# Graph network on one core: leaky sums in PSUM, earlier exponential columns, one fetch of 16 block addresses, and ScalarE weighing part of the rows in the GAT passes

**Profiler page.** One profiled execution on the slowest core, in us unless ns is written; L12 is line 12 of the kernel. 1 busy time (PEld: TensorE's weight loads), 2 busy tenths in 40 slices (PEclk: granted clock), 3 DMA queues, 4 the chain that ended last, 5 costly groups with the idle time before them and its releaser, 6 DMA issues. The chain is left out here.

```text
span 9793.7 us, 88647 instructions
## 1 busy us (share of the span) xinstructions
PE 4773.7 (49%) x25719; PEld 4043.4 (41%) x25719; DVE 5058.2 (52%) x13699; ACT 1089.8 (11%) x3162; POOL 4900.7 (50%) x5168
## 2 busy tenths in 40 slices
PE   2333334444443465656356565754444475444445
PEld 1322223444442344444244444644444465444444
DVE  3222224555557466666466666545555554555556
ACT  2222221000000111111011111100000011000001
POOL 4556553555551555554455555145555503555551
PEclk7666666776776777777677777876766677776667
DMA  3333333444442233333233333444444444444443
GB/s 101 125 116 119 125 109 107 157 156 155 156 156 69 96 116 116 117 109 108 79 116 113 111 116 116 125 160 156 153 150 157 157 114 163 157 157 156 157 155 82
DMA packets 396998, 1264.72 MB, mean 129 GB/s; under 512 B 121980, under 2 KB 175798, under 8 KB 310134
## 3 DMA queue, kind: packets, MB, share of 16 engines
q1 hardware_dynamic: 191152, 762.76, 20.8%
q0 software_dynamic: 201328, 493.18, 17.0%
q10 hardware_dynamic: 4054, 3.24, 0.1%
HBM read 1085.24 MB, written 173.47 MB: 129 GB/s over the span
## 5 line engine op out<-in xcount | busy, mean ns | idle before, releaser
L739 POOL DMA_INDIRECT gathered_rows<-table_l,gather_index x4176 | 4058.5, 972 | 3598.9 <-DVE weighted_rows L1112 1480.0
L1265 PE MATMUL ps<-weighted_rows,onehot 128*128 128x136 f32 (+2 forms) x8320 | 1615.3, 357 | 2237.5 <-DVE acc L1122 1956.8
L1265 PEld LDWEIGHTS ps<-weighted_rows,onehot 128*128 128x128 f32 x8320 | 1415.5, 253 | 2409.0 <-DVE acc L1122 1591.0
L1232 PEld LDWEIGHTS ps<-dst_side,onehot_t 128*128 128x128 f32 x8320 | 1458.2, 256 | 404.8 <-issue 363.9
L1232 PE MATMUL ps<-dst_side,onehot_t 128*128 x8320 | 1516.1, 342 | 111.5 <-issue 80.7
L1122 DVE TENSOR_TENSOR acc<-acc,ps 128x136 f32 (+2 forms) x4160 | 1186.9, 285 | 108.7 <-PE ps L1265 7.2
L1031 DVE TENSOR_TENSOR products<-gathered_rows,ps 128x512 f32<-128x512 f32 x420 | 284.5, 677 | 1114.3 <-remote 1013.0
L739 POOL DMA_INDIRECT weights<-table_l,gather_index x612 | 581.4, 950 | 523.4 <-DVE weighted_rows L1112 351.6
L1023 DVE SCALAR_TENSOR_TENSOR products<-ps,products 128x512 f32<-128x512 f32 x416 | 281.9, 678 | 969.1 <-ACT products L970 853.4
L858 PE MATMUL ps<-gathered_rows,onehot 128*128 128x128 f32 x1664 | 325.5, 361 | 928.8 <-ACT gathered_rows L797 485.4
L821 DVE TENSOR_TENSOR acc<-acc,ps 128x128 f32 x832 | 238.6, 287 | 1013.9 <-remote 850.8
(11 more groups left out here) (294 smaller groups left out, 4997.3 us busy)
## 6 DMA issues: line engine op xcount, KB each, us to landing
onehot_t<-onehots_turned SPq DMA_DIRECT2D x260, 1024.0 KB
onehot<-onehots SPq DMA_DIRECT2D x260, 1024.0 KB
gathered_rows<-table_l,gather_index POOLq DMA_INDIRECT x4176
onehots<-onehot SPq DMA_DIRECT2D x52, 1024.0 KB
onehots_turned<-onehot_t SPq DMA_DIRECT2D x52, 1024.0 KB
table_l<-gathered_rows SPq DMA_DIRECT2D x50, 1024.0 KB, 4.4
segment_flags_sb<-segment_flags SPq DMA_DIRECT2D x1300, 8.2 KB
onehot<-type_mask_rows SPq DMA_DIRECT2D x50, 256.0 KB, 5.2
```

Source lines behind the costliest of these rows:

```text
L739: pool.indirect_dma_start(out=home(v, t // GC)[:, t % GC, :], out_offset=None, in_=table, in_offset=bass.IndirectOffsetOnAxis(ap=e.idx[:, ...
L1232: ins = nc.tensor.matmul(ps[:, BZ + k, g * P:(g + 1) * P], e.ohT[:, u, t * P:(t + 1) * P], kRows[:, bass.ds(bs[t % 8], D)], start=not gat, ...
L1265: ins = nc.tensor.matmul(ps[:, BP + n % 4, 256 * g:256 * g + PW], e.oh[:, u, t, :], exvT[:, t, :], start=True, stop=True)
```

**Old kernel.**

| | value |
|---|---|
| median of three runs | 9801.8 us |
| profiled execution, its own time | 9795.41 us |
| its span | 9793.7 us |
| granted TensorE clock, mean of the span | 0.72 |
| PE busy | 4773.7 us (49%) |
| DVE busy | 5058.2 us (52%) |
| ACT busy | 1089.8 us (11%) |
| POOL busy | 4900.7 us (50%) |

**Reference program.**

```python
def gatv2(x, src, dst, Wl, bl, Wr, br, att, bias, heads, out_ch):
    n = x.shape[0]
    xl = (x @ Wl + bl).reshape(n, heads, out_ch)
    xr = (x @ Wr + br).reshape(n, heads, out_ch)
    e = jax.nn.leaky_relu(xl[src] + xr[dst], NEG_SLOPE)      # 0.2
    score = jnp.einsum('ehc,hc->eh', e, att)
    smax = jax.ops.segment_max(score, dst, num_segments=n)
    ex = jnp.exp(score - smax[dst])
    denom = jax.ops.segment_sum(ex, dst, num_segments=n)
    alpha = ex / (denom[dst] + 1e-16)
    out = jax.ops.segment_sum(xl[src] * alpha[:, :, None], dst, num_segments=n)
    return out.reshape(n, heads * out_ch) + bias
...
x = gatv2(embed, src, dst, Wl1, bl1, Wr1, br1, att1, b1, 4, D // 4)
x = jax.nn.relu(x)
return gatv2(x, src, dst, Wl2, bl2, Wr2, br2, att2, b2, 1, D)
```

**Patch.** In the GAT passes the leaky sum is written back to its PSUM bank and not to the buffer `prod`; the multiplication by the attention vector reads it there, and TensorE waits for that multiplication before it fills the bank again. ScalarE makes the exponential columns of a group one slot earlier in its own order, before the first pair sums of the next group. VectorE loads the 16 block addresses of a slot (eight for the late sums, eight for the first ones) in one call at its start, in all five attention passes. ScalarE weighs the last chunk of four in pass 2, tile by tile and head by head, and the last two in pass 3, tile by tile; VectorE weighs the others.

```diff
+ACT_CHUNKS = {2: 1, 3: 2}
...
 def gather_rows(..., by_act=0):
...
-                    free.wait(pool, pass_no - free_before, J * (s - buffers) + t // GC + 1)
+                    j = t // GC
+                    free.wait(pool, pass_no - free_before, J * (s - buffers) + j + 1)
+                    if j >= J - by_act:
+                        e.act_weighed[pass_no].wait(pool, 0, by_act * (s - buffers) + j - (J - by_act) + 1)
...
+            def weigh_by_act(s, v):
+
+                e.excol_ready.wait(act, a_no, s + 1)
+                for j in range(by_dve, J):
+                    for g in range(GC):
+                        t = GC * j + g
+                        for h in range(H):
+                            ins = nc.scalar.activation(exvH[:, t, h, 0:hs], home(v, j)[:, g, vrow + h * hs:vrow + (h + 1) * hs],
+                                                       ACT.Copy, scale=exvH[:, t, h, hs:hs + 1])
+                    ins.then_inc(e.act_weighed[no].sem, 1)
+
             def slot(s, w, qw, cur=True, chain=True, weigh=True, ahead=True):
                 u, q = two(w, qw)
-                if weigh:
-                    exp_columns(s - 2)
                 if chain:
                     keep_scores(s - 1)
                 if cur:
                     keep_pair_sums(s, 1)
                     keep_column(s, u, q)
+                if weigh and by_act:
+                    weigh_by_act(s - 2, (w - 2) % buffers)
+                if cur:
                     keep_pair_sums(s, 2)
                 if chain:
                     open_scale(s - 1, 1 - u)
                     exps(s - 1)
                 if cur:
                     keep_pair_sums(s, 3)
-                    if ahead:
-                        keep_pair_sums(s + 1, 0)
+                if chain:
+                    exp_columns(s - 1)
+                if cur and ahead:
+                    keep_pair_sums(s + 1, 0)
...
-                    V.scalar_tensor_tensor(e.prod[:, k, :], ps[:, BZ + k, :], 0.2, e.prod[:, k, :], ALU.mult, ALU.max)\
+                    V.scalar_tensor_tensor(ps[:, BZ + k, :], ps[:, BZ + k, :], 0.2, e.prod[:, k, :], ALU.mult, ALU.max)\
...
-                    pr = e.prod[:, j % 2, :].rearrange("p (g d) -> p g d", d=D)
-                    V.tensor_tensor(pr, pr, att.unsqueeze(1).to_broadcast([P, GC, D]), ALU.mult).then_inc(e.att_step.sem, 1)
+                    pr, summed = (t.rearrange("p (g d) -> p g d", d=D) for t in (e.prod[:, j % 2, :], ps[:, BZ + j % 2, :]))
+                    V.tensor_tensor(pr, summed, att.unsqueeze(1).to_broadcast([P, GC, D]), ALU.mult).then_inc(e.att_step.sem, 1)
...
-                                bc(exE[:, GC * j:GC * (j + 1), :], hs), ALU.mult).then_inc(e.exv_ready.sem, 1)
+                                bc(exE[:, GC * j:GC * (j + 1), :], hs), ALU.mult).then_inc(e.exv_ready.sem, 1 if j < by_dve - 1 else 1 + by_act)
...
-                if late:
-                    bb = blocks_of(o, 8)
+                if late and weighs:
+                    both = blocks_of(o, 8, 16)
+                    bb, bp = both[0:8], both[8:16]
...
-                    for j in range(J):
+                    for j in range(by_dve):
                         weigh(p, vp, j)
...
                 if weighs:
-                    bp = blocks_of(p, 0)
                     rescale(p, w % 2, bp[0])
...
-                    e.prod_ready.wait(pe, a_no, c - 1)
+                    if gat:
+                        e.att_step.wait(pe, gat_no, c - 1)
+                    else:
+                        e.prod_ready.wait(pe, a_no, c - 1)
...
+                if n % 2 == 0 and n // 2 >= by_dve:
+                    e.act_weighed[no].wait(pe, 0, by_act * s + n // 2 - by_dve + 1)
```

More of the change, by code:

```diff
@@ L199, in build @@
         rows_weighed = Signal(sem("rows_weighed"), NCH)
+        act_weighed = {no: Signal(sem(f"rows_weighed_by_act_{no}"), 0) for no in ACT_CHUNKS}
         oh_here = [Signal(sem(f"onehot_here_{u}"), 16 * ((NG + 1 - u) // 2)) for u in range(2)]
@@ L246, in build @@
         env.rows_weighed, env.column_kept = rows_weighed, column_kept
+        env.act_weighed = act_weighed
         env.oht_made, env.oht_ready, env.onesF, env.p0_ready, env.p_ready = oht_made, oht_ready, onesF, p0_ready, p_ready
@@ L725, in static, with gather_rows @@
     return isinstance(s, int) and s < below
-def gather_rows(nc, e, block, pass_no, table, home, free, free_before, here, buffers, ways):
+def gather_rows(nc, e, block, pass_no, table, home, free, free_before, here, buffers, ways, by_act=0):
     @block.gpsimd
@@ L896, in attention_pass @@
     vrow = width - D
+    by_act = ACT_CHUNKS.get(no, 0)
+    by_dve = J - by_act
     spare = [e.wts[:, 1024 * j:1024 * (j + 1)] for j in range(3)] + [e.xlN.rearrange("p b d -> p (b d)")[:, 0:1024]]
@@ L914, in attention_pass @@
     with nc.Block() as block:
-        gather_rows(nc, e, block, no, table, home, e.exv_ready, 1, here, buffers, ways)
+        gather_rows(nc, e, block, no, table, home, e.exv_ready, 1, here, buffers, ways, by_act)
         flags_base = [sum(16 * (h + 1) * ((NG + 1 - u) // 2) for h in (4, 4, 1, 8, 8)[0:a_no]) for u in range(2)]
@@ L1122, in add, with blocks_of @@
                 V.tensor_tensor(a, a, ps[:, BP + (t // 2) % 4, at:at + PW], ALU.add).then_inc(e.acc_step.sem, 1)
-            def blocks_of(s, first):
-                return sum_places(nc, e, GT * s + first, 8)
+            def blocks_of(s, first, n):
+                return sum_places(nc, e, GT * s + first, n)
             def slot(s, w, qw, cur=True, chain=True, weighs=True, late=True, index_on=True):
@@ L1138, in late_adds @@
                             add(o, 8 + k, bb[k])
-                if late:
-                    bb = blocks_of(o, 8)
+                if late and weighs:
+                    both = blocks_of(o, 8, 16)
+                    bb, bp = both[0:8], both[8:16]
+                elif late:
+                    bb = blocks_of(o, 8, 8)
+                elif weighs:
+                    bp = blocks_of(p, 0, 8)
                 if late:
```

**Estimate beforehand.** VectorE's nearly unbroken stretch was taken to bound the GAT slot. Savings of 52 x 0.9 + 52 x 1.2 + 156 x 0.2 = 140 us, taken as 120, gave 9680 us, 8 in 10 between 9570 and 9800.

**Outcome.** The edit cost 2.7% of the run time.

The changed kernel takes 10065.3 us, the median of eight runs (10055.5 to 10077.6), against 9801.8 us before: 1.027 times the time, with a 95% interval of 1.0255 to 1.0285. It is slower by 263 us, and 9680 us was forecast.

A forecast was written before the change was run, and what follows sets the result against it.

The forecast's parts named there:

- VectorE works without a break from the last chunk's leaky product to the eighth sum, so what shortens that stretch shortens the slot.: GAT slot: VectorE nearly unbroken from 4211.37 to 4230.23 us; shortening this should shorten the slot, 52 in a pass.
- the 8 us between TensorE's last sums and that copy: GAT slot: TensorE's last sum matmuls start at 4230.28 us; some 8 us later ScalarE can copy the next pair sums.
- One weighing of four saved in pass 2, two in pass 3, 0.68 us each.: VectorE's stretch in the GAT passes: one weighing removed in pass 2, two in pass 3, 0.68 us each.
- 0.79 us before the rescale saved.: VectorE before the rescale: the 0.79 us in which the second eight addresses are fetched is removed from the stretch.
- Eight more addresses at the front cost 0.6 us.: Front of VectorE's slot: eight more addresses add an estimated 0.6 us, where the first eight leave 0.32 us open.
- The leaky sum in PSUM moves no time.: GAT passes: 512-column vector operations take 0.68 us with or without PSUM; bank release 0.7 us later, but TensorE arrives later still.
- The earlier exponential columns save nothing.: ScalarE's exponential columns one place earlier: no time saved, because the front of the slot waits on the addresses.
- The other side: addresses in full at the front, 9840 us.: Front of all 260 slots: eight addresses cost 1.4 us, outweighing the weighings, giving 9840 us; slower overall had chance 0.13.

**Why the prediction was wrong.**

The main cause of the 263 us: a signal of TensorE that is held back by the gathers. In each slot of a GAT pass TensorE adds source and destination rows in four chunks (the pair sums) and signals each one to ScalarE and VectorE. The signal of the third came 1.9 us after its matmuls before the change (median), and comes 13.6 to 13.8 us after them now; it is over 5.5 us late, or held, in 93 of 94 slots looked at, and was in none. In nearly all of them it comes only when the slot's 16 gathers are over, so that ScalarE's and VectorE's work on that chunk falls into the stretch from the last gather of a slot to the first of the next. That is 2.3 us of the 3.16 us by which the slot grew (27.71 to 30.87 us in pass 2). The other 0.85 us are the fetch of 16 addresses in place of eight, which lies in the same stretch.

That the gathers hold the signals is shown: with the gathers left out of the GAT passes all but at their start, the lag was 0.01 us and the slot 18.3 and 17.6 us instead of 30.9 and 30.8. Whether it is their issue, their packets or their landings is not. What brings the third signal into the hold is shown in part. Putting the leaky sum in PSUM, with nothing else of the change, does it (1.0465 times the time, 81 of 94 slots held), while TensorE's later release of the bank, alone, does nothing (0.9993, 1 of 94). One fetch of 16 addresses with the earlier columns, alone, does it as well (1.0196, 81 of 94), and weighing on ScalarE, alone, does it in pass 2 (1.0158, 38 of 47). Why parts so unlike each other tip it stays open, as does which of the addresses and the columns does; the two were not tried apart.

Point by point:

- *VectorE works without a break from the last chunk's leaky product to the eighth sum, so what shortens that stretch shortens the slot.* This is the step that failed. The slot was set by the gathers: before the change it was 22.98 us from the first gather to ScalarE's copy of the fourth chunk, which waits for the held signal, and 4.73 us from there to the next first gather. Only the work in the 4.73 us is on the path. The row was there to see: ScalarE's idle time of 10.45 us ended by "remote", while every engine had been idle for 2 us. I took the 8 us between TensorE's last sums and that copy for TensorE's time, though its rows in between end at 4235.23.
- *One weighing of four saved in pass 2, two in pass 3, 0.68 us each.* The weighings taken off VectorE lie behind the first one, which starts the gathers. With ScalarE's weighing alone, pass 3 kept its 27.7 us, where I had counted up to 1.4 us for it; with the weighing put back on VectorE in the changed kernel, the time was 1.026 times that of before instead of 1.027. The term was worth nothing.
- *0.79 us before the rescale saved.* This idle time, in which the second eight addresses were fetched, lies inside the gathers as well. Passes 1, 4 and 5, which have of the change only the one fetch and the earlier columns, moved by +0.2, -0.2 and +0.1 us a slot, against 0.2 us saved in the forecast.
- *Eight more addresses at the front cost 0.6 us.* This part does lie on the path, and it costs more: VectorE idles 1.17 us ahead of the first weighing operation where it idled 0.32 us, 0.85 us more. Of that, 0.50 us are the load itself (0.60 us for eight, 1.10 us for 16), and 0.35 us lie between its end and the operation. Over the 104 slots of the two GAT passes this makes 88 us, an estimate from these medians. The Trainium skill, page "DMA: Bandwidth & Descriptors", section "Latency and other measured facts", has about 600 ns as the floor of such a load; the trace's 0.597 us for eight agrees, and 16 in one load take 1.10 us, so joining two fetches saved 0.1 us of loading and moved 0.5 us of it onto the path.
- *The leaky sum in PSUM moves no time.* The two operations did keep their length (687 and 676 ns against 678 and 683), and TensorE's later release alone cost nothing. Yet with the leaky sum put back into SBUF the changed kernel came down from 1.027 to 1.0116, and this part alone cost 4.65%: it is the dearest part, by a way that no duration of a row shows.
- *The earlier exponential columns save nothing.* True for the pattern of before, where VectorE did not wait for them. In held slots they look to be worth some 3 us: 7.16 us from the copy of the fourth chunk to the next gather with them, 10.3 us without them and with the leaky sum alone, where VectorE waits for them. This fits that the whole change costs 2.7% and one of its parts 4.65%, though the columns were not tried by themselves.
- *The other side: addresses in full at the front, 9840 us.* Named as the strongest way to a slower kernel, with 1.4 us for eight more. The fetch did cost 0.85 us a slot in the GAT passes, but it was not the main way that came, and the range ended at 9800 us.

That a signal can come late behind a matmul whose row has ended agrees with the Trainium skill, page "Perfetto Trace Analysis", section "Per-engine timelines": the end of a matmul in the profile is an estimate, and its semaphore is changed when PSUM has acknowledged the written bytes. By that rule VectorE's PSUM traffic and TensorE's signals meet at one place, and the pair of runs on the leaky sum (1.0465 with the traffic, 0.9993 with the wait alone) goes with it. The fetch with the earlier columns does not: it held as many signals without that traffic. No run here shows the acknowledgement itself.

**What to carry to other kernels.**

Before pricing what an engine does, find the stretch that closes the loop: take the time from one slot's first gather to the next, and look what every engine does in its last microseconds. Where all are idle and the wait is put down to "remote", the row that ends it is late for a reason outside the rows, and the engine that looks busiest up to there isn't the bound. Check a pattern of waits part by part: of three parts that each cost 1.6 to 4.7% alone, the sum was no guide to the whole, which cost 2.7%.

**What the runs showed of the hardware.**

- While 16 indirect gathers are under way (0.94 us each, one every 1.25 us), TensorE's completion signals lag by up to 15 us; with no gathers they lag by 0.01 us. The last of them arrive together, within 0.27 us (before) and 0.22 us (after) in the slots shown, and the copy that waits for the first of them starts 3.1 and 4.1 us after the start of the last gather (medians of the GAT passes). The matmuls go on being dispatched in the meantime.
- VectorE's and ScalarE's signals are not held: from 3400 to 4500 us they come 0.01 us after their operations in both kernels, 99 of 100 recorded ones within 0.012 us.
- The hold isn't complete: the second chunk's signal, 1.9 and 3.5 us after the first gather in the slots shown, came through at once in every slot looked at of both kernels, the third chunk's before the change came 1.9 us late in the median, 11.5 us after the first gather in the slot shown, and single ones are recorded there as late as 15.8 and 19.3 us after it.
- A load of eight addresses into VectorE's registers takes 0.60 us and one of 16 takes 1.10 us, and VectorE's next operation follows 0.47 and 0.82 us after its end.
- With nothing gathered, the same slot runs in 18.3 us instead of 30.9, and TensorE has a granted clock of 0.92 from 3400 to 3900 us where the changed kernel has 0.74.
